# Batches of two rounds, four weight slots and more additions on GpSimd in a DLRM pairwise kernel

## The chip, the cores and the metric

One of the eight cores of a Trainium2 chip runs the kernel, all in fp32. The metric is the device time of one execution in microseconds. Three executions of the kernel before took 1229.26, 1230.88 and 1231.41 us, so its median is 1230.88 us.

## The reference, cut to what matters

There are 2048 samples with 40 categorical fields. Each field has a table of rows of 64 numbers. The 780 pairs of fields have a 64 x 64 matrix each (`param`).

```python
e = stack([tbl_f[ids[:, f]] for f in range(40)], axis=1)       # (2048, 40, 64)
p, q = e[:, rowidx], e[:, colidx]                              # the 780 pairs i < j
z = einsum('bie,fie,bif->bi', p, param, q)                     # (2048, 780): p^T W q for each pair
h = concatenate([z, dense_ctx], axis=1)                        # 780 + 16
h = maximum(h @ W_top1 + b_top1, 0)                            # 512
h = maximum(h @ W_top2 + b_top2, 0)                            # 256
y = h @ W_top3                                                 # (2048, 1)
```

## The kernel before, in words

The batch is worked in four quarters (0 to 3) of 512 samples. Each quarter is a list of 200 jobs; job numbers below count within a quarter.

The embeddings come in by indirect DMA: GpSimd issues one gather per field and 128 samples (L467), eight for a pair of fields. A pair p (0 to 19) is then transposed by TensorE (`transpose_pair`, L639) into `x_ps`, and ScalarE copies it to `q_sb` (L510). SyncE spreads it by DMA into `emb_t` (L423). `pair_position` says ahead of which job TensorE transposes a pair, and `gather_position` behind which job GpSimd issues its gathers. The first two pairs of quarter 0 are picked by matmuls instead (L652).

A job contracts two fields with half of the columns of the matrices of four other fields. On TensorE (`contract`, L668 to L675) it is two matmuls on the two row halves of the array, side by side, each in two passes of 512 columns, into one of three slots of `u` in PSUM. TensorE waits for the product of three jobs before. VectorE multiplies `u` with the other embeddings into one of 22 slots of `prod` (L612 to L623). Four jobs that belong together are a round; at the end of each group of jobs a round has only two (cross and inner). The groups start at jobs 0, 2, 8, 18, 32, 50, 72, 98, 128 and 162 (`START`).

The sum over the 32 or 64 numbers of a product is a matmul with ones, on four 32-column tiles of the array side by side, into `z_ps` (`sum_batch`, L701). A full round has two halves. `added_by` says who adds the second half to the first ahead of the sum: VectorE (L597), a DMA that accumulates, issued by GpSimd (L489, called a fold here), GpSimd itself (L475, two additions for a round), or nobody; then the sum takes both halves, which is four passes instead of two. GpSimd runs its gathers, folds and additions in one order, that of the jobs; the fold behind job j waits until the product of job j is there.

A batch is what is summed in one go: one full round, with a round of two jobs ahead of it where there is one (`make_batches`). It is summed 13 jobs behind its last job (`Z_LAG`), in quarter 0 earlier up to job 50. TensorE does in each step j, in this order: transposes, then pieces of the three dense layers of the quarter before, then the contraction of job j, then sums. TensorE's order is written out in the loop at L728. The dense layers of a quarter run in jobs 13 to 56 of the next.

The matrices come in chunks of five jobs (320 KB) into three slots of `w_sb`, issued by SyncE (L409) once the last job of the chunk that held the slot is contracted, that is, some ten jobs ahead. SyncE issues the spreads of a pair (eight DMAs for two pairs) and these loads in one order too.

Of the kernel before, what the change touches and what calls it, by code (L numbers as in the profile page):

```python
# [16 lines left out]
QUARTERS = 4  # L17
# [11 lines left out]
PICKED = len(FIRST_FIELDS) // 2  # L29
# [13 lines left out]
START = []  # L43
# [4 lines left out]
JOBS = len(JOB_LIST)  # L48
# [3 lines left out]
BY_PAIR = 5  # L52
# [9 lines left out]
def first_of_pair(t, p):  # L62

    return min(n for n in range(JOBS) if job_at(t, n)[1] == p or p % 2 == 0 and job_at(t, n)[1:3] == (p + 1, p // 2))


END = QUARTERS * JOBS
CHUNK = 5
CHUNKS = JOBS // CHUNK
W_SLOTS = 3  # L70
NAT_SLOTS = 8
Q_SLOTS = 6
U_SLOTS = 3
# [3 lines left out]
Z_LAG = 13  # L77
# [6 lines left out]
ROUNDS = []  # L84
# [17 lines left out]
PLACES = place_rounds()  # L102
# [4 lines left out]
def make_batches():  # L107


    out, first = [], 0  # L110
    for n in range(1, len(ROUNDS) + 1):
        if n == len(ROUNDS) or ROUNDS[n - 1][1] == 4 or PLACES[n][0] != PLACES[first][0]:
            out.append((first, n))
            first = n
    return out


BATCHES = make_batches()
NB = len(BATCHES)

# [40 lines left out]
def added_by(t, r):  # L161


    first, jobs, _ = ROUNDS[r]
    if jobs != 4 or t == 0 and first < START[5] or t == QUARTERS - 1 and first >= JOBS - 13:
        return None
    if t > 0 and first < START[4]:
        return "vector"
    if t > 0 and first < START[5]:
        return "dma"  # L170
    i = [m for m in range(len(ROUNDS)) if ROUNDS[m][1] == 4].index(r)
    if i % 3 == 2:

        last = t == QUARTERS - 1
        return "pool" if last or t > 0 and (i // 3) % 2 == 0 else None
    return "dma"


# [36 lines left out]
def pair_position(t, p):  # L215

    G, h = divmod(p, 2)
    if t == 0:
        return first_of_pair(t, p) if G < BY_PAIR else START[G] - 4 + 4 * h
    if p < 10:  # L220
        return t * JOBS + (-14, -10, -9, -5, 0, 3, 7, 11, 23, 24)[p]
    return t * JOBS + START[G] - 12 + 4 * h

GATHER_JOBS = [-116 + 14 * p for p in range(7)] + [-16, -8, 1, 5, 8, 12, 16, 20, 27, 35, 45, 56, 70]


def gather_position(t, p, n):

    if t == 0:
        if p < 13:
            return 0
        return 46 + n if p == 13 else 54 + 10 * (p - 14) + 10 * n // 8

    if t == 1 and p < 7:
        return JOBS - 86 + (82 * p + 82 * n // 8) // 8
    first, last = GATHER_JOBS[p], GATHER_JOBS[p + 1] if p < PAIRS - 1 else JOBS + GATHER_JOBS[0]
    return t * JOBS + first + (last - first) * n // 8


def sum_position(t, b):

    end = batch_end(t, b)
    if t == 0 and end <= START[3]:

        return min(s for s in START if s >= end) - 1
    if t == 0 and end <= START[5]:
        return end - 1 + EARLY_LAG
    return t * JOBS + end - 1 + Z_LAG  # L250


def h1_position(t, m, part):
# [25 lines left out]
def build(nc, tables, ids, ids_first, pick_rows, w_chunks, w1, b1, w2, b2, w3, dense_t, identity, ones_two, ones_four, out):  # L279
    with ExitStack() as ctx:  # L280
# [14 lines left out]
        emb_t = sb("emb_t", [P, QUADS - 1, 2, QB])  # L295
        w_sb = sb("w_sb", [P, W_SLOTS, CHUNK, P])
        prod = sb("prod", [P, PROD_SLOTS, 2, QB])
# [61 lines left out]
        for j in range(END):  # L359
            for t, p in pairs_at[j]:  # L360
                x_number["pair", t, p] = len(x_number)
            for t, m in h1_at[j]:
                x_number["h1", t, m] = len(x_number)
            for t, m in h2_at[j]:
                x_number["h2", t, m] = len(x_number)
            for t in y_at[j]:
                x_number["y", t, 0] = len(x_number)

            assert not any(h1_position(t, m, 0) < j < h1_position(t, m, 1) for t in T for m in range(4)) or not (
                pairs_at[j] or h2_at[j] or y_at[j])  # L370
        gathers_at = {j: [] for j in range(END)}
        for t in T:
            for p in range(PAIRS):
# [2 lines left out]
        sums_at = {j: [] for j in range(END + Z_LAG)}  # L376
# [27 lines left out]
        def _(sp):  # L404
            def load_w(g):
                if g >= W_SLOTS:

                    sp.wait_ge(u_ready, (g - W_SLOTS + 1) * CHUNK)
                sp.dma_start(w_sb[:, g % W_SLOTS, :, :].rearrange("p n m -> p (n m)"), w_chunks[g if g < CHUNKS else CHUNKS + g % CHUNKS]  # L409
# [29 lines left out]
            for j in range(END):  # L439
# [8 lines left out]
                if j == W1_POSITION + 3 * KT:  # L448
# [3 lines left out]
                    sp.dma_start(b2_sb[:], b2).then_inc(mlp_weights_loaded, DMA)  # L452
                g, at = divmod(j, CHUNK)
                if at == CHUNK - 1 and g + W_SLOTS < QUARTERS * CHUNKS:
                    load_w(g + W_SLOTS)
# [171 lines left out]
        def _(pe):  # L627
            def transpose_pair(t, p):
                g = t * PAIRS + p

                if g == PICKED:
                    pe.wait_ge(consts_loaded, 3 * DMA)
                times = g // NAT_SLOTS + (0 if g % NAT_SLOTS < PICKED else 1)
                pe.wait_ge(gathered[g % NAT_SLOTS], times * (2 * BT * DMA))
                n = x_number["pair", t, p]
                if n > 0:
                    pe.wait_ge(x_taken, n)
                for b in range(BT):
                    mm = nc.tensor.transpose(x_ps[:, b * P:b * P + P],  # L639
                                             nat[:, g % NAT_SLOTS, b, :, :].rearrange("p a e -> p (a e)"), ident[:])  # L640
                mm.then_inc(x_ready, 1)
# [36 lines left out]
            def sum_batch(t, b):  # L678
                lo, hi = BATCHES[b]
                pe.wait_ge(prod_ready, t * JOBS + batch_end(t, b))  # L680
                for r in range(lo, hi):
                    if (t, r) in FOLD_DMA:
                        i = FOLD_DMA[t, r]
                        pe.wait_ge(folded[i % FOLD_SEMS], (i // FOLD_SEMS + 1) * DMA)
                    elif (t, r) in FOLD_POOL:
                        pe.wait_ge(pool_folded, FOLD_POOL[t, r] + 1)
                    elif (t, r) in FOLD_VECTOR:
                        pe.wait_ge(vector_folded, FOLD_VECTOR[t, r] + 1)
                z_block = PLACES[lo][0]
                if (lo == 0 or PLACES[lo - 1][0] != z_block) and t * KT + z_block > 0:  # L690
                    pe.wait_ge(z_copied, t * KT + z_block)
                for r in range(lo, hi):
                    row = PLACES[r][1]
                    jobs = ROUND_JOBS[t, r]
                    unit = len(jobs) == 4
                    pattern = four[:, 28 - row:60 - row] if unit else two[:, 30 - row:62 - row]
                    halves = 2 if unit and added_by(t, r) is None else 1
                    for half in range(halves):
                        for a in range(tiles_of(r)):
                            n = jobs[(2 if unit else 1) * (a // 2) + half]  # L700
                            mm = nc.tensor.matmul(z_ps[32 * a:32 * a + 32, :], pattern,  # L701
                                                  prod[:, PROD_SLOT[t * JOBS + n], a % 2, :],
                                                  start=(half == 0 and opens(r, a)),
                                                  stop=(half == halves - 1 and ends(r, a)))
                mm.then_inc(summed, 1)
# [22 lines left out]
            for j in range(END):  # L728
                for t, p in pairs_at[j]:
                    if t == 0 and p < PICKED:  # L730
                        pick_pair(p)
                    else:
                        transpose_pair(t, p)
                for t, m in h1_at[j]:
                    if t == 0 and m == 0:
                        pe.wait_ge(mlp_weights_loaded, (KT + 4) * DMA)
                    if m == 0:
                        pe.wait_ge(z_copied, t * KT + LAST)
                    pe.wait_ge(x_taken, x_number["h1", t, m])
                    first_layer(t, m, x_ps[:], range(4))  # L740
                for t, m in h1_rest_at[j]:
                    first_layer(t, m, x_ps[:], range(4, KT)).then_inc(x_ready, 1)
                for t, m in h2_at[j]:
                    pe.wait_ge(x_taken, x_number["h2", t, m])
                    second_layer(m, x_ps[:]).then_inc(x_ready, 1)
                for t in y_at[j]:
                    pe.wait_ge(x_taken, x_number["y", t, 0])
                    third_layer(x_ps[0:1, :]).then_inc(x_ready, 1)
                contract(*divmod(j, JOBS))
                for t, b in sums_at[j]:  # L750
                    sum_batch(t, b)

            t = QUARTERS - 1
# [94 lines left out]
```

## Time and profile before

| | |
|---|---|
| profiled execution | 1234.41 us |
| its span, first to last instruction | 1232.6 us |
| DVE (VectorE) busy | 993.4 us, 81% |
| POOL (GpSimd) busy | 838.3 us, 68% |
| ACT (ScalarE) busy | 84.6 us, 7% |
| matmul passes of contractions (L673, L675) | 1520 on each row half |
| sums (L701) | 1968 records, four or three side by side |
| gathers (L467), folds (L489), GpSimd additions (L475) | 624, 103, 46 |
| granted TensorE clock, mean | 0.997 |

PE is TensorE's matmuls, PEld its weight loads, DVE VectorE, POOL GpSimd, SP SyncE, ACT ScalarE. L12 is line 12 of the kernel. In a timeline a row has its start and its length in microseconds, the engine, the line, the operation and its tiles, how many were merged, and in brackets the idle time before it and what ended that. Ends of matmuls are modelled, so a pass shows 0.59 us though the next may start before that: starts are what counts. On GpSimd about 0.3 us of issuing, which is not busy time, lies ahead of each gather.

### The profile page before, as it was taken

To read this page: it belongs to the slowest core of one execution; us is meant where nothing else is said; L and a number is where in the kernel's file an instruction comes from. 1 tells how busy PE (TensorE), PEld (TensorE's weight loads), DVE (VectorE), ACT (ScalarE), POOL (GpSimd) and SP (SyncE) were. 2 spreads that over 40 slices of the span, in tenths; PEclk is the share of its full clock that TensorE was granted. 3 is DMA by queue.
4 is the path that set the end of the run, shared out by engine and by line. 5 is a ranking of instruction groups with operands and counts; after the bars stand their busy time and mean duration, and the time that the engine had idled before them with its cause. 6 is when DMAs were issued, how large, how long until landed. Compare 5 with 4: busy or idle time off the path is not lost.

```text
span 1232.6 us, 14813 instructions
## 1 busy us (share of the span) xinstructions
PE 1200.9 (97%) x5848; PEld 422.2 (34%) x5848; DVE 993.4 (81%) x890; ACT 84.6 (7%) x137; POOL 838.3 (68%) x777
## 2 busy tenths in 40 slices
PE   6899899999999999999999999999999998999999
PEld 2333233333333333333333333333333333333333
DVE  6677788998876789989886688999887767999960
ACT  0000000000100000000100100000000010000001
POOL 6777777677777677776887776776787786434420
PEclk9999999999999999999999999999999998999999
DMA  5453999989524999998922799998972398898840
GB/s 143 126 152 105 191 218 205 226 186 219 142 61 111 213 199 208 221 196 195 213 76 74 160 231 203 210 208 180 222 164 64 75 222 184 191 213 187 189 96 0
DMA packets 75494, 205.81 MB, mean 167 GB/s; under 512 B 20074, under 2 KB 20458, under 8 KB 62242
## 3 DMA queue, kind: packets, MB, share of 16 engines
q0 software_dynamic: 34800, 128.50, 53.6%
q1 hardware_dynamic: 39744, 75.20, 19.2%
q10 hardware_dynamic: 882, 1.17, 0.3%
q8 instruction: 47, 0.77, 0.3%
q14 instruction: 21, 0.17, 0.0%
HBM read 77.90 MB, written 0.01 MB: 63 GB/s over the span
## 4 chain that ended last, share of the span: by engine, by line
PE 84%; POOL 7%; DMA 4%; issue 3%; DVE 2%; DVEq 0%; ACT 0%
PE u L673 49%; PE z_ps L701 17%; POOL nat L467 7%; PE x_ps L712 6%; PE x_ps L639 3%; DMA w_sb<-in_w_chunks 3%; PE u L668 3%; PE u L712 2%; PE x_ps L718 2%; DVE prod L612 2%; PE u L675 1%; DMA prod<-prod 1%; PE u L771 1%; PE x_ps L724 0%; DMA ids_sb<-in_ids 0%
## 5 line engine op out<-in xcount | busy, mean ns | idle before, releaser
L612 DVE TENSOR_TENSOR prod<-u,emb_t 128x1024 f32<-128x1024 f32 x720 | 834.1, 1216 | 159.1 <-PE u L675 157.2
L467 POOL DMA_INDIRECT nat<-in_tbl,ids_sb x624 | 628.9, 1008 | 187.7 <-issue 184.0
L673 PE MATMUL u<-q_sb,w_sb 64*128 64x512 f32 x1520 | 731.7, 611 | 13.3 <-ACT q_sb L510 6.9
L675 PE MATMUL u<-q_sb,w_sb 64*128 64x512 f32 x1520 | 732.3, 611 | 0.0
L673 PEld LDWEIGHTS u<-q_sb,w_sb 64*128 64x128 f32 x1520 | 260.1, 186 | 424.3 <-issue 260.8
L675 PEld LDWEIGHTS u<-q_sb,w_sb 64*128 64x128 f32 x1520 | 260.0, 186 | 0.0
L701 PE MATMUL z_ps<-prod,four 128*32 128x512 f32 x1728 | 248.0, 601 | 3.7 <-issue 2.2
L489 POOL DMA_DIRECT2D prod<-prod x103 | 100.4, 975 | 140.8 <-DVE prod L612 140.1
L475 POOL TENSOR_TENSOR prod<-prod 128x1024 f32<-128x1024 f32 x46 | 109.2, 2377 | 14.1 <-DVE prod L612 13.5
L701 PEld LDWEIGHTS z_ps<-prod,four 128*32 128x32 f32 x1728 | 45.5, 108 | 155.8 <-issue 78.3
L510 ACT ACTIVATE q_sb<-x_ps 128x512 f32<-128x512 f32 x80 | 47.9, 599 | 616.5 <-PE x_ps L639 571.5
L712 PE MATMUL x_ps<-z_t,w_sb 128*128 128x512 f32 x168 | 78.5, 607 | 0.0
L639 PEld LDWEIGHTS x_ps<-ident,nat 128*128 128x128 f32 x312 | 32.7, 141 | 60.7 <-issue 59.9
L617 DVE TENSOR_TENSOR prod<-u,q_sb 128x1024 f32<-128x1024 f32 x40 | 48.6, 1215 | 5.1 <-PE u L675 5.1
L639 PE MATMUL x_ps<-ident,nat 128*128 128x128 f32 x312 | 51.2, 287 | 0.0
L621 DVE TENSOR_TENSOR prod<-u,q_sb 64x512 f32<-64x512 f32 x40 | 27.2, 680 | 27.1 <-PE u L670 27.0
L712 PEld LDWEIGHTS x_ps<-z_t,w_sb 128*128 128x128 f32 x168 | 29.9, 189 | 47.6 <-issue 47.6
L701 PE MATMUL z_ps<-prod,two 128*32 128x512 f32 x240 | 42.4, 604 | 2.8 <-DMA prod<-prod 2.8
L668 PE MATMUL u<-q_sb,w_sb 64*128 64x512 f32 x80 | 44.0, 629 | 0.0
L670 PE MATMUL u<-q_sb,w_sb 64*128 64x512 f32 x80 | 44.0, 629 | 0.0
L597 DVE TENSOR_TENSOR prod<-prod 128x2048 f32<-128x2048 f32 x18 | 41.2, 2288 | 0.1
L533 ACT ACTIVATE z_t<-z_ps 128x512 f32<-128x512 f32 (+1 forms) x28 | 16.7, 597 | 295.2 <-PE z_ps L701 295.2
(28 smaller groups left out, 207.6 us busy)
## 6 DMA issues: line engine op xcount, KB each, us to landing
prod<-prod POOLq DMA_DIRECT2D x103, 1024.0 KB, 9.5
w_sb<-in_w_chunks SPq DMA_DIRECT2D x160, 320.0 KB
emb_t<-q_sb SPq DMA_DIRECT2D x288, 64.0 KB
nat<-in_tbl,ids_sb POOLq DMA_INDIRECT x624
w_sb<-in_w SPq DMA_DIRECT2D x7, 256.0 KB
z_t<-in_ids_first SPq DMA_DIRECT2D x4, 256.0 KB, 6.3
h<-in_tbl ACTq DMA_DIRECT2D x4, 224.0 KB
w_sb<-in_w SPq DMA_DIRECT2D x1, 512.0 KB
```

Source lines behind the costliest of these rows:

```text
L467: nc.gpsimd.indirect_dma_start(out=nat[:, g % NAT_SLOTS, b, f, :], out_offset=None, in_=tables[2 * p + f], in_offset=bass.IndirectOffsetOn ...
L475: return nc.gpsimd.tensor_tensor(prod[:, PROD_SLOT[low], :, :], prod[:, PROD_SLOT[low], :, :], prod[:, PROD_SLOT[high], :, :], ALU.add)
L489: nc.gpsimd.dma_start(prod[:, low:low + 2, :, :], prod[:, high:high + 2, :, :], accum_op=ALU.add).then_inc(folded[FOLD_DMA[fold] % FOLD_SE ...
L510: nc.scalar.activation(q_sb[:, q_slot(t, p), :], x_ps[:], ACT.Copy).then_inc(x_taken, 1)
L612: nc.vector.tensor_tensor(prod[:, slot, :, :], u[:, j % U_SLOTS, :, :], emb_t[:, g, half:half + 1, :].to_broadcast([P, 2, QB]), ALU.mult). ...
L617: nc.vector.tensor_tensor(prod[:, slot, :, :], u[:, j % U_SLOTS, :, :], q_sb[:, s:s + 1, :].to_broadcast([P, 2, QB]), ALU.mult).then_inc(p ...
L639: mm = nc.tensor.transpose(x_ps[:, b * P:b * P + P], nat[:, g % NAT_SLOTS, b, :, :].rearrange("p a e -> p (a e)"), ident[:])
L668: nc.tensor.matmul(u[:, j % U_SLOTS, 1, :], w[0:E, :], q_sb[0:E, q_slot(t, p), :], start=True, stop=True)
L673: nc.tensor.matmul(u[:, j % U_SLOTS, 0, :], w[0:E, :], q_sb[0:E, q_slot(t, p), :], start=True, stop=True)
L675: nc.tensor.matmul(u[:, j % U_SLOTS, 1, :], w[E:P, :], q_sb[E:P, q_slot(t, p), :], start=True, stop=True).then_inc(u_ready, 1)
L701: mm = nc.tensor.matmul(z_ps[32 * a:32 * a + 32, :], pattern, prod[:, PROD_SLOT[t * JOBS + n], a % 2, :], start=(half == 0 and opens(r, a) ...
L712: mm = nc.tensor.matmul(to, w1_sb[:, k, m * P:m * P + P], z_t[:, k, :], start=(k == 0), stop=(k == LAST))
```

## The change: what it does

Six edits, made together:

1. Chunks of four jobs (256 KB) in four slots, instead of five jobs in three slots.
2. A batch that begins in jobs 8 to 97 takes two full rounds (with the rounds of two jobs between them) unless a block of `z_t` ends. Such a batch is summed 11 jobs behind its last job, if the last two of its rounds before the end are full; other batches keep 13. There are 38 batches in a quarter instead of 47.
3. In quarters 1 and 2 GpSimd adds every third full round of jobs 50 to 161; before it added every sixth full round of jobs 50 to 199 there. It has 29 such rounds instead of 23. Nobody adds those of jobs 162 to 199 now in these quarters.
4. In quarter 0 pairs 3, 5, 7 and 9 are transposed one job earlier, and pairs 4, 6 and 8 right behind the contraction of the job before, ahead of the sum there, instead of behind it.
5. Gathers of quarters 1 to 3 are issued up to six jobs earlier.
6. In quarter 0 the eight gathers of pair 13 are issued every second job instead of every job.

```diff
-CHUNK = 5
+CHUNK = 4
-W_SLOTS = 3
+W_SLOTS = 4
...
     for n in range(1, len(ROUNDS) + 1):
-        if n == len(ROUNDS) or ROUNDS[n - 1][1] == 4 or PLACES[n][0] != PLACES[first][0]:
+        full = sum(jobs == 4 for _, jobs, _ in ROUNDS[first:n])
+        if (n == len(ROUNDS) or PLACES[n][0] != PLACES[first][0]
+                or full == (2 if START[2] <= ROUNDS[first][0] < START[7] else 1)):
...
     if i % 3 == 2:
 
-        last = t == QUARTERS - 1
-        return "pool" if last or t > 0 and (i // 3) % 2 == 0 else None
+        return "pool" if t == QUARTERS - 1 or t > 0 and first < START[9] else None
     return "dma"
...
     if t == 0:
+        if p % 2 and PICKED < p < 2 * BY_PAIR:
+
+            return first_of_pair(t, p) - 1
         return first_of_pair(t, p) if G < BY_PAIR else START[G] - 4 + 4 * h
...
-GATHER_JOBS = [-116 + 14 * p for p in range(7)] + [-16, -8, 1, 5, 8, 12, 16, 20, 27, 35, 45, 56, 70]
+GATHER_JOBS = [-116 + 27 * p // 2 for p in range(7)] + [-22, -13, -5, 1, 5, 9, 13, 17, 24, 33, 43, 55, 69]
...
-        return 46 + n if p == 13 else 54 + 10 * (p - 14) + 10 * n // 8
+        return 46 + 2 * n if p == 13 else 54 + 10 * (p - 14) + 10 * n // 8
...
-    return t * JOBS + end - 1 + Z_LAG
+    lo, hi = BATCHES[b]
+    return t * JOBS + end - 1 + Z_LAG - (2 if hi - lo > 1 and ROUNDS[hi - 2][1] == 4 else 0)
...
+        pairs_behind = {j: [(0, p) for p in range(2 * PICKED, 2 * BY_PAIR, 2) if pair_position(0, p) == j + 1]
+                        for j in range(END)}
...
-                    else:
+                    elif j == 0 or (t, p) not in pairs_behind[j - 1]:
                         transpose_pair(t, p)
...
                 contract(*divmod(j, JOBS))
-                for t, b in sums_at[j]:
+                for t, b in sums_at[j][:-1]:
+                    sum_batch(t, b)
+                for t, p in pairs_behind[j]:
+                    transpose_pair(t, p)
+                for t, b in sums_at[j][-1:]:
                     sum_batch(t, b)
```

## Rows read from the trace of the kernel before

**Rows 1.** Page, busy time of each engine, share of the span, instructions.

```profile
PE 1200.9 (97%) x5848; PEld 422.2 (34%) x5848; DVE 993.4 (81%) x890; ACT 84.6 (7%) x137; POOL 838.3 (68%) x777
```

**Rows 2.** Waits: engine, line, waited for; us in total, times, longest.

```profile
PEld u L673 <- DMA w_sb<-in_w_chunks: 10.1, 6, 4.8
...
PE u L673 <- ACT q_sb L510: 6.9, 9, 0.8
...
PE u L673 <- DMA w_sb<-in_w_chunks: 6.0, 3, 3.9
...
PEld x_ps L639 <- DMA nat<-in_tbl,ids_sb: 0.8, 1, 0.8
```

**Rows 3.** Timeline of TensorE, quarter 2, jobs 108 to 114.

```profile
779.86 0.59 PE L673 MATMUL u<-q_sb,w_sb 64*128 64x512 f32 x1
...
781.38 0.69 PE L673 MATMUL u<-q_sb,w_sb 64*128 64x512 f32 x1
...
781.91 0.59 PE L673 MATMUL u<-q_sb,w_sb 64*128 64x512 f32 x1
...
786.63 0.59 PE L673 MATMUL u<-q_sb,w_sb 64*128 64x512 f32 x1
```

**Rows 4.** Timeline of TensorE, quarter 2, jobs 70 and 71.

```profile
731.01 0.59 PE L673 MATMUL u<-q_sb,w_sb 64*128 64x512 f32 x1
...
733.42 0.69 PE L668 MATMUL u<-q_sb,w_sb 64*128 64x512 f32 x1
```

**Rows 5.** Timeline, quarter 0, jobs 24 to 31: TensorE and VectorE.

```profile
66.70 0.66 PE L673 MATMUL u<-q_sb,w_sb 64*128 64x512 f32 x1 [0.78 <-ACT q_sb L510]
...
67.86 6.88 DVE L612 TENSOR_TENSOR prod<-u,emb_t 128x1024 f32<-128x1024 f32 x6 [0.33 <-PE u L675]
...
74.20 0.59 PE L668 MATMUL u<-q_sb,w_sb 64*128 64x512 f32 x1
```

**Rows 6.** Timeline of TensorE, job 75 of quarter 3.

```profile
1035.59 1.22 PE L673 MATMUL u<-q_sb,w_sb 64*128 64x512 f32 x1 [3.91 <-DMA w_sb<-in_w_chunks]
```

**Rows 7.** Stretches: us, busy time of PE, PEld, DVE, ACT, POOL; PEclk, DMA share, GB/s.

```profile
511.70:554.30 42.60, 42.60 (x224) 14.58 (x222) 39.43 (x36) 1.79 (x3) 31.26 (x30) 1.00 0.92 197
...
1027.90:1066.60 38.70, 34.79 (x170) 12.41 (x168) 30.51 (x28) 1.80 (x3) 22.40 (x18) 0.91 0.85 191
...
1103.70:1145.40 41.70, 41.70 (x218) 14.33 (x216) 39.47 (x36) 1.80 (x3) 17.07 (x12) 1.00 0.89 189
```

**Rows 8.** Timeline, quarter 2, jobs 35 to 49: VectorE, GpSimd and TensorE.

```profile
677.60 4.62 DVE L612 TENSOR_TENSOR prod<-u,emb_t 128x1024 f32<-128x1024 f32 x4 [1.68 <-PE u L675]
...
690.21 1.01 POOL L489 DMA_DIRECT2D prod<-prod  x1
...
697.10 0.59 PE L673 MATMUL u<-q_sb,w_sb 64*128 64x512 f32 x1
...
698.55 1.06 PE L701 MATMUL z_ps<-prod,four 128*32 128x512 f32 x8 [0.85 <-issue]
```

**Rows 9.** Line L489, the folds: time from issue to landing.

```profile
DMA to landing us min/median/max: 7.7/9.5/11.7
```

**Rows 10.** GpSimd's groups in the first 110 us: count, busy us, mean ns, idle before.

```profile
L467 POOL DMA_INDIRECT nat<-in_tbl,ids_sb x86 | 81.6, 949 | 28.4 <-issue 25.9 <-DMA ids_sb<-in_ids 2.5
```

**Rows 11.** Chain of waits of quarter 0 (start us, us, what) where GpSimd's queue ends.

```profile
122.98 8.31 DMA prod<-prod
```

**Rows 12.** Timeline of quarter 0: TensorE's transposes and sums, GpSimd's folds.

```profile
106.66 0.65 PE L639 MATMUL x_ps<-ident,nat 128*128 128x128 f32 x4
...
149.29 1.06 PE L701 MATMUL z_ps<-prod,four 128*32 128x512 f32 x8 [0.62 <-issue]
...
153.87 1.01 POOL L489 DMA_DIRECT2D prod<-prod  x1
```

**Rows 13.** GpSimd's groups in jobs 128 to 161 of quarter 1.

```profile
L489 POOL DMA_DIRECT2D prod<-prod x6 | 5.9, 987 | 5.5 <-DVE prod L612 5.5
L475 POOL TENSOR_TENSOR prod<-prod 128x1024 f32<-128x1024 f32 x2 | 4.9, 2432 | 0.0
```

## The prediction

> **What bounds the kernel now.** I read the page's busy times first. TensorE is busy for 1200.9 of 1232.6 us; VectorE for 81%, GpSimd for 68% [rows 1]. The list of waits then has little that stops TensorE: weights 6.0 us on its matmuls (the 10.1 on its weight loads are partly the same time), copies of transposed pairs 6.9 us in nine waits [rows 2]. So the price of each piece of TensorE's work decides, and I read it from starts in the timeline. A pass follows a pass after 0.43 us, so a job takes 0.86. Where one folded round is summed in between, the next job's first pass starts 1.52 us after the last one, and its second 0.53 later [rows 3]: 1.52 - 0.43 + 0.10 = 1.19 us, of which two passes are 0.86 and 0.34 is the change of the array's shape to and fro. Two rounds in one go, or one that nobody added, leave 2.41 [rows 4], so two passes more cost 0.86 to 0.89.
>
> Next to it stands VectorE. Six products in a row take 6.88 us and one 1.21, so one follows another after 1.13 us [rows 5]. TensorE may be three jobs ahead. Four jobs fit. A run of six takes 781.38 to 786.63 = 5.25 us [rows 3] instead of 0.53 + 10 x 0.43 = 4.8, so it waits 0.4; a run of eight takes 7.50 [rows 5] instead of 6.5 and waits 1.0. That is 0.27 a job beyond four and a half, VectorE's 1.13 less TensorE's 0.86.
>
> **The change part by part.** The sum is against the profiled execution, 1234.4 us.
>
> *A, additions.* By `added_by`, rounds 54, 80, 106, 132 and 156 of quarters 1 and 2 get GpSimd's additions, 170 and 194 lose theirs: three rounds fewer per quarter take four passes. 6 x 0.86 = -5.2 us. The trace has the same difference: jobs 128 to 161 take 42.60 us in quarter 1, where one sum in that stretch has an unadded round, and 41.70 in quarter 3, where none has [rows 7].
>
> *B, fewer interludes.* Nine per quarter go. One of them stands beside the second layer, where TensorE changes shape anyway; I count it at nothing. 8 x 0.34 x 3 quarters = -8.2 us (quarter 0 is in F).
>
> *C, longer runs.* From job 50 on, a later quarter has sums behind jobs 50, 58, 68, 74, 80, 90, 98, 104 and 114, and transposes or layers ahead of 56, 60, 64, 86 and 90. That leaves runs of 5 (51-55), 6 (69-74), 6 (75-80), 5 (81-85), 8 (91-98), 6 (99-104) and 10 (105-114); transposes break the rest. At 0.27 a job they wait 0.1 + 0.4 + 0.4 + 0.1 + 1.0 + 0.4 + 1.5 = 4.0 us, less 0.4 for 109-114, there already: 3.6 x 3 = +10.8 us. Bounds: 0, if VectorE is always idle enough, and twice it, if each run starts with VectorE behind. I take the middle, as both rows agree on the slope.
>
> *D, weights.* Job 75 waits in all three later quarters: 3.9 us in quarter 3 and 2.1 in the other two [rows 2, 6]. After the long wait the pass took 1.22 us instead of 0.69, at a granted clock of 0.91 over that stretch [rows 6, 7], so for a while TensorE ran at the lower of its two levels, 1.2 GHz; I count 2.0 us for it. A load will be issued twelve jobs ahead instead of ten, 2 x 1.25 = 2.5 us earlier, and behind job 63 rather than 64, so ahead of a pair's spreads on SyncE's queue, not behind them. -8.0 us; bounds -8.3 and 0. Forty more loads are issued; SyncE, which only issues, hides that, and were it late the load behind it would be, by one issue.
>
> *E, the late fold.* In quarter 2 the product of job 35 is done at 678.8, but GpSimd comes to its fold at 690.2; the sum behind job 48 starts 1.45 us after the last pass instead of 0.53 [rows 8]. Quarter 3 repeats it. Gathers that start six jobs earlier, one round's additions (194) less and a sum two jobs later take it away: -1.7 us, 0 to -1.8.
>
> *F, quarter 0.* Seven of the nine copies of 0.77 us [rows 2] would be hidden by edit 4, and eight interludes go. But this quarter hangs on GpSimd: a gather every 1.25 us (949 ns and 0.30 of issue) [rows 10]; 96 of them lie ahead of the fold at 122.98 [rows 11], so from 3.0 us on. One transpose already waits for its gather [rows 2]. Pair 11, the tenth gathered, is issued by 3.0 + 80 x 1.25 = 103.0 us and transposed at 106.7 [rows 12]. So up to job 50 under 3 us can be won. With edit 6 that fold stands behind 92, at 118. The third still lands about 149, which the sum at 149.3 waited for [rows 12]. The fold at 153.9 [rows 12] is then summed two jobs sooner, behind job 90; with 9.5 us [rows 9] it lands at 163.4. TensorE would be there at 149.3 + 2.8 for the six passes behind job 80 + 9.8 for ten jobs = 161.9, so it waits 1.5 us. The long runs 81-90, 99-104 and 105-114 add 3.4 us of VectorE. I take +1, between -2 (the whole head start kept) and +3.
>
> *G, folds closer to their sums, and a fuller GpSimd.* A product ends 2.4 us after its job's first pass when VectorE is free (66.70 to 67.86 + 1.21 in [rows 5]) and a job later when it is not; I take 3.2 us to the fold's issue. It lands 7.7, 9.5 or at most 11.7 us later [rows 9]. At lag 11 the sum comes about 14.5 us behind (twelve jobs, at 1.2): 1.8 us to spare at the median, -0.4 at worst, and an addition of 2.4 us ahead of it in the queue eats that. In jobs 128 to 161 of quarters 1 and 2 GpSimd waits 5.5 us for VectorE now [rows 13]. It gets four more additions, 4 x 2.4 = 9.7, and a gather: about 5.5 us of backlog by job 161, against 14 jobs x 1.24 - 3.2 - 9.5 = 4.7 us to spare at lag 13. I take 1.5 us each in quarters 1 and 2 and 0.3 in quarter 3, which gathers nothing ahead: +3.3; bounds 0 and 15 (rival 2).
>
> Sum: -5.2 - 8.2 + 10.8 - 8.0 - 1.7 + 1 + 3.3 = -8.0, so 1226.4 us. The profiled execution is 3.5 us over the median of the timed ones. Quarter 3's weights cost it some 5 us more than the other quarters' did, so I take the surplus to be that wait, saved here in full, and leave 1226.4 as it is. Were the surplus spread over everything, it would be 1223.
>
> **The rivals.** 1. TensorE alone sets the time: neither VectorE nor GpSimd answers. Then C and G fall away, F becomes -7 x 0.77 - 8 x 0.34 = -8.1, and the sum is -5.2 - 8.2 - 8.0 - 1.7 - 8.1 = -31: 1203. For it speaks the 97%; against it the run of eight that waited 1.0 us and the transpose that waited for its gather. The Trainium skill, TensorEngine Tiling (Array Packing), Tiling Modes, says that a change of tiling mode drains TensorE; by that rule alone every interlude saved is won, which is this rival. The 0.34 us agree with a drain; the runs of six and eight show what the rule does not count.
>
> 2. GpSimd becomes the bound in jobs 72 to 161 of quarters 1 and 2 (slower). Its backlog shows fully at the sums: 5.5 us at the end of each, and 2 us at the sums behind 90 and 98, 7.5 x 2 = 15 instead of 3.3. That gives 1238. It decides where folds are issued over 3 us behind their products around jobs 110 to 155. For it: 5.5 us of room against 9.7 of additions. Against it: jobs 162 to 199 lose two rounds and clear it, and quarter 3 bears the same additions now.
>
> 3. Nothing comes of the weights: loads of 256 KB land as late, since DMA is busy at 0.85 to 0.92 [rows 7], or the timed runs never had the long wait. Without D: 1234.4, or 1230.9 on the scale of the median; no change.
>
> **How the numbers follow.** Forecast (1222 to 1230) 0.48, of which 0.06 lie within 0.2% of before, about what a measurement of this kernel can tell from no change; rival 1, 0.09; rival 2, 0.20; rival 3, 0.23. Faster 0.42 + 0.09 = 0.51, same 0.06 + 0.23 = 0.29, slower 0.20. The range leaves out rival 1 and the worse half of rival 2: 1217 to 1236; with C at its lower bound the sum is 1215.6, with C at twice its size 1237.2, so it nearly holds these too.
>
> **What would show it.** A: 48 records of sums fewer, eight for each of six rounds. B and C: gaps of 2.4 us where two of 1.5 were, and runs 91-98 and 105-114 that wait 1.0 and 1.5 us. D: no wait of TensorE for weights, clock 1.00 around job 75. E: no gap over 0.53 ahead of the sum behind job 50. F: quarter 0 at most 2 us shorter than now. G: waits of sums for folds behind 90 and 98, under 2 us. I am wrong if long runs wait for nothing, or if sums wait for folds over 3 us at a time.

## The result, and the profile after

The changed kernel takes 1235.42 us (median of six runs, 1234.81 to 1236.31) beside 1230.26 us (1229.26 to 1231.41) for the kernel before. The ratio is 1.0041, 95% interval 1.0029 to 1.0054. It was forecast at 1226.4 and faster; it is slower by 5.2 us. The profiled execution took 1236.31 us, 1.9 more than that of before.

Every engine's busy time moved as the change says, and TensorE's share even rose to 98%. Page of the kernel after, busy time, answering to [rows 1]:

```profile
PE 1203.7 (98%) x5800; PEld 419.3 (34%) x5800; DVE 991.0 (80%) x890; ACT 84.5 (7%) x137; POOL 867.6 (70%) x789
```

TensorE has 48 records fewer, as forecast, yet is busy 2.8 us longer: a pass is drawn 0.59 us long or more where the next may start after 0.43, so a wait of up to 0.16 us a pass counts as busy, and a pace that VectorE sets hides in this number. Waits in the kernel after, VectorE's on sums and TensorE's (columns as in [rows 2]):

```profile
DVE prod L621 <- PE z_ps L710: 27.5, 8, 5.6
...
PE x_ps L648 <- DMA nat<-in_tbl,ids_sb: 5.5, 4, 2.7
...
PE z_ps L710 <- DMA prod<-prod: 3.4, 4, 2.6
...
PE u L682 <- ACT q_sb L519: 1.5, 2, 0.8
PE u L682 <- DVE prod L621: 1.4, 4, 0.4
...
PE u L682 <- DMA w_sb<-in_w_chunks: 0.5, 1, 0.5
```

Of the 6.0 us for weights and the 6.9 for copies [rows 2] little is left. Sums wait for folds a little longer than in the kernel before, which had one such wait, in quarter 0:

```profile
PE z_ps L701 <- DMA prod<-prod: 2.8, 1, 2.8
```

New, but for 0.8 us on a weight load [rows 2], are transposes that wait for gathers and, in the first row of the list above, VectorE waiting for sums, which it never did before.

A run is a row of contractions with nothing between them. The run of ten, jobs 105 to 114 of quarter 2, answers to [rows 3]. Timeline of TensorE (last pass of job 104, the sum, first two passes of job 105, last pass of job 114):

```profile
781.03 0.59 PE L682 MATMUL u<-q_sb,w_sb 64*128 64x512 f32 x1
...
781.58 1.06 PE L710 MATMUL z_ps<-prod,four 128*32 128x512 f32 x8
...
782.58 0.69 PE L682 MATMUL u<-q_sb,w_sb 64*128 64x512 f32 x1
...
783.11 0.59 PE L682 MATMUL u<-q_sb,w_sb 64*128 64x512 f32 x1
...
792.35 0.59 PE L682 MATMUL u<-q_sb,w_sb 64*128 64x512 f32 x1
```

782.58 to 792.35 are 9.77 us where 0.53 + 18 x 0.43 = 8.3 would do: 1.5 us of waiting, none of it in the list of waits. I therefore counted it from starts: inside a run, whatever a pass starts later than 0.43 us behind the one before it (0.53 for a run's second). By quarter, in us:

| waits inside runs | q0 | q1 | q2 | q3 |
|---|---|---|---|---|
| before | 6.4 | 1.6 | 1.6 | 4.3 (2.7 of it passes at the lowered clock, [rows 7]) |
| after | 10.6 | 7.3 | 9.3 | 7.2 |

The run with the lowered clock, jobs 75 to 78 of quarter 3, waits for nothing in quarters 1 and 2, and its passes start 0.85 us apart, so all of its 2.7 us is the clock's. In quarter 2 of the kernel after, 0.8 us is a wait for weights.

Stretches of the kernel after (columns as in [rows 7]): jobs 128 to 161 of quarter 1, a stall at the start of quarter 1, jobs 69 to 90 and 128 to 161 of quarter 3. The first and the last window begin 0.7 and 1.1 us ahead of job 128 and are as long as these jobs take by their starts:

```profile
515.70:557.50 41.80, 41.71 (x216) 14.28 (x214) 39.41 (x36) 1.79 (x3) 36.29 (x32) 1.00 0.91 202
318.50:324.60 6.10, 3.49 (x16) 0.95 (x12) 2.71 (x3) 0.00 (x0) 4.64 (x5) 0.74 0.85 205
1030.70:1059.00 28.30, 28.04 (x145) 9.56 (x142) 25.32 (x23) 1.79 (x3) 19.46 (x15) 1.00 0.92 204
1104.20:1146.00 41.80, 41.71 (x218) 14.31 (x214) 39.50 (x37) 1.79 (x3) 16.62 (x11) 1.00 0.89 192
```

Quarter 1 now needs the 41.8 us that quarter 3 needs, and around job 75 of quarter 3 the clock is 1.00: terms A and D. The stall of the second row had no term. Timeline of the kernel after there, GpSimd's fold of the round that ends with job 193 of quarter 0, then TensorE:

```profile
310.72 1.02 POOL L498 DMA_DIRECT2D prod<-prod  x1
...
318.52 0.59 PE L682 MATMUL u<-q_sb,w_sb 64*128 64x512 f32 x1
...
321.73 1.93 PE L710 MATMUL z_ps<-prod,four 128*32 128x512 f32 x8 [2.61 <-DMA prod<-prod]
323.59 1.11 PE L648 MATMUL x_ps<-ident,nat 128*128 128x128 f32 x4
324.64 0.77 PE L677 MATMUL u<-q_sb,w_sb 64*128 64x512 f32 x1
```

The sum starts 3.2 us after the last pass instead of 0.53, and behind the pause the passes run slower (1.93 us for a sum that takes 1.06 elsewhere; granted clock 0.74 over the stretch). Quarter 1 loses 4.4 us in its first eight jobs.

### The profile page after: what moved, and what is told of

Same layout as the page of the kernel before. It is cut to its first block, busy times and chain, and to the rows that moved or that the text cites. A ratio compares the mean times of both kernels' runs of the same rounds, so it can differ in the third digit from the quotient of the medians.

```text
span 1234.3 us, 14740 instructions
## 1 busy us (share of the span) xinstructions
PE 1203.7 (98%) x5800; PEld 419.3 (34%) x5800; DVE 991.0 (80%) x890; ACT 84.5 (7%) x137; POOL 867.6 (70%) x789
## 4 chain that ended last, share of the span: by engine, by line
PE 70%; POOL 16%; DVE 5%; DMA 5%; issue 4%; DVEq 0%; ACT 0%
PE u L682 39%; PE z_ps L710 15%; POOL nat L476 11%; PE x_ps L721 6%; DVE prod L621 4%; DMA prod<-prod 4%; POOL prod L484 3%; PE x_ps L648 3%; PE u L721 2%; PE u L677 2%; PE x_ps L727 2%; POOL prod L498 2%; DMA w_sb<-in_w_chunks 1%; PE u L684 1%; PE u L784 1%
## 5 line engine op out<-in xcount | busy, mean ns | idle before, releaser
L682 PE MATMUL u<-q_sb,w_sb 64*128 64x512 f32 x1520 | 739.7, 612 | 6.7 <-ACT q_sb L519 1.5
L684 PE MATMUL u<-q_sb,w_sb 64*128 64x512 f32 x1520 | 740.7, 613 | 0.0
L682 PEld LDWEIGHTS u<-q_sb,w_sb 64*128 64x128 f32 x1520 | 254.4, 186 | 434.3 <-issue 263.8
L684 PEld LDWEIGHTS u<-q_sb,w_sb 64*128 64x128 f32 x1520 | 253.7, 186 | 0.0
L710 PE MATMUL z_ps<-prod,four 128*32 128x512 f32 x1680 | 238.0, 603 | 4.9 <-DMA prod<-prod 3.4
L484 POOL TENSOR_TENSOR prod<-prod 128x1024 f32<-128x1024 f32 x58 | 138.5, 2392 | 15.0 <-DVE prod L621 14.7
L626 DVE TENSOR_TENSOR prod<-u,q_sb 128x1024 f32<-128x1024 f32 x40 | 48.7, 1217 | 3.9 <-PE u L684 3.9
L677 PE MATMUL u<-q_sb,w_sb 64*128 64x512 f32 x80 | 43.8, 628 | 0.0
L679 PE MATMUL u<-q_sb,w_sb 64*128 64x512 f32 x80 | 43.8, 628 | 0.0
```

The costliest lines, as they stand in the source:

```text
L484: return nc.gpsimd.tensor_tensor(prod[:, PROD_SLOT[low], :, :], prod[:, PROD_SLOT[low], :, :], prod[:, PROD_SLOT[high], :, :], ALU.add)
L626: nc.vector.tensor_tensor(prod[:, slot, :, :], u[:, j % U_SLOTS, :, :], q_sb[:, s:s + 1, :].to_broadcast([P, 2, QB]), ALU.mult).then_inc(p ...
L677: nc.tensor.matmul(u[:, j % U_SLOTS, 1, :], w[0:E, :], q_sb[0:E, q_slot(t, p), :], start=True, stop=True)
L682: nc.tensor.matmul(u[:, j % U_SLOTS, 0, :], w[0:E, :], q_sb[0:E, q_slot(t, p), :], start=True, stop=True)
L684: nc.tensor.matmul(u[:, j % U_SLOTS, 1, :], w[E:P, :], q_sb[E:P, q_slot(t, p), :], start=True, stop=True).then_inc(u_ready, 1)
```

## The experiments

Each kernel was timed beside the kernel before, whose median lay between 1228.6 and 1231.4 us from one session to the next; so ratios decide, each with its 95% interval. Edits are numbered as in the list of changes. A trace is of one execution, which can lie some us from its kernel's median.

**e1, edit 2 alone**

```diff
 before
...
+                or full == (2 if START[2] <= ROUNDS[first][0] < START[7] else 1)):
...
+    return t * JOBS + end - 1 + Z_LAG - (2 if hi - lo > 1 and ROUNDS[hi - 2][1] == 4 else 0)
```

> The kernel before with edit 2 alone (two rounds a batch, 11 jobs behind). Theory V (longer runs of contractions wait for VectorE, about 5 us more in each of quarters 1 to 3 and 4 in quarter 0, against 2.7 us of interludes saved in each): slower by 6 to 11 us, 1236 to 1241 us; the waits inside runs grow from 14 to about 30 us, and sums wait for folds no more than now. Rival P (the loss is GpSimd's and the folds', from edits 3 and 5): two rounds a batch save their interludes, 1220 to 1228 us; or, if the lag of 11 is the trouble, sums wait for folds over 5 us in all while runs don't wait.

1244.3 us, ratio 1.0113 (1.0091 to 1.0135). Waits inside runs are 10.1, 6.9, 8.3 and 6.9 us, and sums wait 8.1 us for folds. The batches alone cost 12.9 us, more than the whole change does and more than I had expected: sums wait for folds, which I had put at no more than before.

**e2, the change without edit 2**

```diff
 after
...
-                or full == (2 if START[2] <= ROUNDS[first][0] < START[7] else 1)):
+        if n == len(ROUNDS) or ROUNDS[n - 1][1] == 4 or PLACES[n][0] != PLACES[first][0]:
```

> The changed kernel with edit 2 undone (one full round a batch, 13 jobs behind), all else as changed. V: the long runs go, so 6 to 11 us faster than the changed kernel, 1224 to 1229 us, and faster than before. P: the stall at the start of quarter 1 and a fuller GpSimd stay, 1233 to 1240 us.

1229.4 us, ratio 0.9987 (0.9976 to 0.9999). Waits inside runs fall to 7.0, 2.9, 1.7 and 1.9 us. The batches are most of the loss, but the rest wins less than forecast, and the time is just above the range expected: the first eight jobs of quarter 1 still take 12.9 us instead of 10.5.

**e3, edit 1 alone**

```diff
 before
-CHUNK = 5
+CHUNK = 4
...
-W_SLOTS = 3
+W_SLOTS = 4
```

> The kernel before with edit 1 alone (chunks of four jobs in four slots). If loads issued twelve jobs ahead remove the waits at job 75: no wait of TensorE for weights over 1 us, 2 to 4 us faster, 1226 to 1228 us (the timed runs seem to have waits of 1 to 2 us each, not the 6 us of the profiled one). If smaller loads land as late: no change, 1229 to 1231 us.

1225.69 us, ratio 0.9964 (0.9949 to 0.9978); its trace has no wait for weights, and its span is 7.9 us shorter than that of the profiled kernel before. By their starts jobs 72 to 89 are shorter by 1.1, 1.1 and 6.1 us in quarters 1 to 3, so term D held, and the late sum behind job 48 [rows 8] is mostly gone too. In the medians the gain is less, 4 to 6 us.

**e4, edit 5 alone**

```diff
 before
-GATHER_JOBS = [-116 + 14 * p for p in range(7)] + [-16, -8, 1, 5, 8, 12, 16, 20, 27, 35, 45, 56, 70]
+GATHER_JOBS = [-116 + 27 * p // 2 for p in range(7)] + [-22, -13, -5, 1, 5, 9, 13, 17, 24, 33, 43, 55, 69]
```

> The kernel before with edit 5 alone (gathers of quarters 1 to 3 up to six jobs earlier). If the gathers ahead of the folds of jobs 189 and 193 of quarter 0 make the sum behind job 6 of quarter 1 late, as the trace of the changed kernel has it: that stall (3 to 4 us) appears, the waits ahead of the sum behind job 48 of quarters 2 and 3 (1.7 us) go, 1231 to 1234 us. Rival: the stall belongs to the faster TensorE of the changed kernel and does not appear: 1228 to 1230 us.

1231.87 us, ratio 1.0008 (0.9995 to 1.0021). The late sums behind job 48 are gone (0.9 us each in quarters 2 and 3), but at the start of quarter 1 two sums wait for their folds and 2.6 us go. Nothing is won.

**e5 and e6, VectorE made faster, without and with edit 2**

From job 64 of quarter 0 on these two kernels leave out a quarter of the columns of every unit and cross product, so that VectorE needs 0.96 us for a product instead of 1.22. TensorE, the additions, folds, gathers and loads do all that they did.

```diff
 before (e5), before with edit 2 (e6)
...
+                    cols = QB if j < 64 else 3 * QB // 4
-                        prod[:, slot, :, :], u[:, j % U_SLOTS, :, :],
+                        prod[:, slot, :, 0:cols], u[:, j % U_SLOTS, :, 0:cols],
...
```

> The kernel before, but from job 64 of quarter 0 on VectorE forms three quarters of each unit and cross product (384 of the 512 columns); the rest of the buffer keeps old values. TensorE, the additions, folds, gathers and weights do what they did. This is the base for the next run, with a VectorE that needs about 0.9 us a job (1.22 x 0.75) and so no longer sets the pace of a run (1.07 us a job on TensorE). Theory V (inside runs TensorE waits for VectorE alone): of the 14 us of waits inside the runs of the profiled kernel before, about 4 lie in jobs 0 to 63 of quarter 0 or at the lowered clock; the other 8 to 10 go: 1219 to 1224 us beside 1231. Theory F (TensorE is held by folds, weights and gathers, VectorE only happens to be late then): the freed time is waited for elsewhere, 1228 to 1231 us.

> The same shortened products (three quarters of the columns from job 64 of quarter 0 on) with the batches of two rounds, edit 2 alone, on top. With full products these batches cost 12.9 us (1244.3 beside 1231.4). Theory V: the some 18 us of added waits inside longer runs are VectorE's pace and go; what the 32 interludes less give (8.2 us) stays, against it stand at most the 8 us for which sums waited for folds in jobs 50 to 72: between 8 us faster and 1 us slower than the kernel with shortened products and single batches, likeliest 4 faster. Theory F (merged sums, 11 jobs behind, wait for folds, and buffers come free too late): still 8 to 13 us slower than that kernel.

e5: 1223.56 us, ratio 0.9952 (0.9934 to 0.9969). e6: 1225.22 us, ratio 0.9966 (0.9951 to 0.9981). Waits inside runs of quarters 1 to 3 fall to 0.3, 0.4 and 0.3 us in e5 and to 0.6, 1.2 and 0.6 in e6. The same run of ten in e6, first pass and last:

```profile
779.65 0.69 PE L678 MATMUL u<-q_sb,w_sb 64*128 64x512 f32 x1
...
787.91 0.59 PE L678 MATMUL u<-q_sb,w_sb 64*128 64x512 f32 x1
```

8.26 us, the 8.3 worked out above: with shorter products the run waits for nothing. Edit 2 costs 12.9 us with full products and 1.7 with short ones. That is outside the range expected, 8 us faster to 1 slower. TensorE waits for e5,

```profile
PE u L675 <- DMA w_sb<-in_w_chunks: 3.0, 3, 1.4
PE z_ps L703 <- DMA prod<-prod: 2.6, 1, 2.6
```

and for e6:

```profile
PE z_ps L706 <- DMA prod<-prod: 10.9, 5, 4.0
...
PE u L678 <- DMA w_sb<-in_w_chunks: 4.6, 3, 2.6
```

8.3 us more for folds and 1.6 more for weights stand against the 8.2 us of interludes (a sum between two runs, with its two changes of the array's shape) that edit 2 saves. These waits are no account of the 1.7 us, though: the profiled execution of e6 took 1230.5 us, 5.3 over its median, and the spans of the two traces differ by 8.0 us. What the medians show is that 11 of the 12.9 us go with VectorE's time, so most of the cost is VectorE's (theory V). Folds come on top: in e1 and e6, where GpSimd adds only every sixth round, sums at lag 11 wait for them 8.1 and 10.9 us.

**e7, the change without edit 5**

```diff
 after
+GATHER_JOBS = [-116 + 14 * p for p in range(7)] + [-16, -8, 1, 5, 8, 12, 16, 20, 27, 35, 45, 56, 70]
```

> The kernel after, with edit 5 undone (gathers where the kernel before has them). Theory G (the 4.4 us stall at the start of quarter 1 comes from the gathers that stand ahead of the last folds of quarter 0): it goes, and the waits behind job 50 (1.7 us in all) come back: 1232 to 1233.5 us beside 1235.4. Rival (the stall comes from the additions that GpSimd now has to do, or from the batches): the stall stays, and the waits behind job 50 come on top: 1236 to 1238 us.

1231.89 us, ratio 1.0011 (1.0000 to 1.0022). TensorE there, last pass of job 6 and the sum behind it:

```profile
317.92 0.59 PE L682 MATMUL u<-q_sb,w_sb 64*128 64x512 f32 x1
...
318.44 1.06 PE L710 MATMUL z_ps<-prod,four 128*32 128x512 f32 x8
```

No stall, because GpSimd issues the fold 6.5 us earlier than in the kernel after (310.72), as fewer of the next quarter's gathers stand ahead of it:

```profile
304.21 1.02 POOL L498 DMA_DIRECT2D prod<-prod  x1
```

Theory G holds.

**e8, edits 1 and 3** (the expectations from here on number GpSimd's additions 4; in the list of changes they are edit 3)

```diff
 before with CHUNK = 4, W_SLOTS = 4
+        return "pool" if t == QUARTERS - 1 or t > 0 and first < START[9] else None
```

> The kernel before with edits 1 and 4 alone: weights in four slots of four jobs, GpSimd adds the third rounds of jobs 50 to 162. Weights alone gave 1225.7 us. Theory P (each addition spares TensorE four sum passes, 0.43 us of an interlude; 12 additions, 5.2 us): 1220 to 1222 us. Rival (GpSimd comes late with the folds behind its 2.4 us additions, and the sums wait for them): 1225 to 1229 us.

1221.52 us, ratio 0.9932 (0.9915 to 0.9949): faster than both kernels. By starts four stretches in each of quarters 1 and 2, jobs 50 to 71, 90 to 97, 115 to 127 and 128 to 161, are shorter than in e3 by 0.86 us, and jobs 8 to 17 of the quarters behind, with the sum of a round that lost its addition, are longer by as much: term A, -5.2 us. The span is 5.3 us shorter, but that it agrees so well is luck: other differences between the two traces, new waits for weights of 1.5 us among them, happen to cancel.

**e9, edits 1, 3, 4 and 6** (the new order of quarter 0, edits 4 and 6, is called edit 6 in the expectation)

```diff
 after with edits 2 and 5 undone
...
-                or full == (2 if START[2] <= ROUNDS[first][0] < START[7] else 1)):
...
-GATHER_JOBS = [-116 + 27 * p // 2 for p in range(7)] + [-22, -13, -5, 1, 5, 9, 13, 17, 24, 33, 43, 55, 69]
...
```

> The kernel after with the batches and the gathers of edits 2 and 5 undone: weights, GpSimd's additions and the new order of quarter 0 (edit 6: transposes of the second pairs one job earlier, behind the run, and the gathers of the pair 13 spread by two jobs). Beside weights and additions alone it differs by edit 6 only. Forecast's step F: about 1 us dearer, 1221 to 1224. Rival: the waits of quarter 0 that the kernel after shows (x_ps for gathers, 5.5 us) are edit 6's and cost their full length: 1225 to 1228 us.

1222.73 us, ratio 0.9929 (0.9903 to 0.9956); not told apart from e8 by its ratio. In the trace quarter 1 begins at 312.1 us, 1.8 later than in e8; but it begins at 310.0 in e2, which has edits 4 and 6 too, and between 310.3 and 310.9 in e3, e8, e11 and e12, which don't. So term F, about 1 us dearer, is not contradicted and not shown either; and the longer runs of quarter 0, which F counts, aren't in this kernel.

**e10, e8 with batches of two rounds in jobs 8 to 31 only**

```diff
 e8
...
+                or full == (2 if START[2] <= ROUNDS[first][0] < START[4] else 1)):
...
```

> Weights and additions (1221.5 us) with batches of two rounds in jobs 8 to 31 of each quarter alone. There the two layers, h, break the runs into three jobs or fewer. Theory V (a merged batch pays where the longer run that it leaves stays under four jobs or so): the interludes that go are won, 1.2 us a quarter as the trace of the kernel after shows between jobs 8 and 32 of quarters 1 to 3, less 0.8 for the product of job 33 if it still waits: 1217 to 1220.5 us. Rival (merging costs wherever it stands, through sums that hold product buffers longer or wait for folds): 1222 to 1226 us.

1222.59 us, ratio 0.9936 (0.9910 to 0.9961): nothing won, against 1217 to 1220.5 expected. By its starts each of quarters 1 to 3 gains 1.2 us on e8 between jobs 18 and 32 and loses 1.4 to 1.5 between 32 and 50. There VectorE stands still, the products of job 32 and of 33 onward in quarter 2 of e10:

```profile
668.38 1.22 DVE L614 TENSOR_TENSOR prod<-u,emb_t 128x1024 f32<-128x1024 f32 x1
675.24 6.88 DVE L614 TENSOR_TENSOR prod<-u,emb_t 128x1024 f32<-128x1024 f32 x6 [5.64 <-PE z_ps L703]
```

In the kernel after these are three of the eight waits of 27.5 us shown above. The slot of job 33's product still holds job 12's, which the batch of jobs 12 to 21 gives back only with its sum behind job 34. The run 35 to 37 then starts with VectorE two products behind and waits 0.8 us.

**e11, e8 with the later part of edit 5**

```diff
 e8
+GATHER_JOBS = [-116 + 14 * p for p in range(7)] + [-16, -8, 0, 4, 7, 11, 14, 17, 24, 33, 43, 55, 69]
```

> Weights and additions (1221.5 us) with the gathers of edit 5 except those of the pairs 7 to 9 of a quarter, which stay where the kernel before has them (16 and 8 jobs ahead of the quarter's start, and at it). Theory G (edit 5's loss comes from the gathers ahead of the last folds of a quarter alone; its gain is the waits behind job 50): no stall at the start of quarter 1, waits behind job 50 gone: 1219 to 1221 us. Rival (those waits are hidden by edits 1 and 4 already, or the gathers come late elsewhere): 1221 to 1224 us.

1221.41 us, ratio 0.9927 (0.9901 to 0.9952), the same as e8: in e8 the late sum of quarter 2 and 3 is gone already, so there was nothing to win. Nor was anything lost: the first eight jobs of quarter 1 take 10.5 us. Here pairs 14 to 19 are gathered as in edit 5, pairs 9 to 13 one or two jobs earlier than before, and pairs 0 to 8, which stand around the seam of two quarters, as before; the stall needs those of edit 5.

**e12, e8 with GpSimd's additions up to job 199**

```diff
 e8
+        return "pool" if t > 0 else None
```

> Weights and additions (1221.5 us) with GpSimd adding the third rounds of jobs 162 to 199 of quarters 1 and 2 as well. Theory P (0.43 us of TensorE for each addition, some 2 to 4 more of them): 1219.5 to 1221 us. Rival (in these jobs GpSimd has the gathers of the next quarter, and sums there wait for a late addition or fold): 1222 to 1226 us.

1232.67 us, ratio 1.0011 (0.9995 to 1.0027), 11 us dearer than e8 and dearer than either figure expected. In quarter 2 of e12, the last pass of job 48, the sum behind it, and the fold of jobs 32 to 35 that it needs:

```profile
694.06 0.59 PE L672 MATMUL u<-q_sb,w_sb 64*128 64x512 f32 x1
...
700.38 1.08 PE L700 MATMUL z_ps<-prod,four 128*32 128x512 f32 x4 [5.72 <-issue]
```

```profile
692.14 1.01 POOL L488 DMA_DIRECT2D prod<-prod  x1
```

The same fold in e8:

```profile
681.59 1.01 POOL L488 DMA_DIRECT2D prod<-prod  x1
```

GpSimd has no room between job 162 of one quarter and job 50 of the next: three rounds more in each of quarters 1 and 2 come out as 7.7 and 8.2 us lost in jobs 32 to 50 of the quarters behind them.

**e13 and e14, the batch of jobs 12 to 21 summed two jobs earlier, in e10 and in the kernel after**

```diff
-    return t * JOBS + end - 1 + Z_LAG - (2 if hi - lo > 1 and ROUNDS[hi - 2][1] == 4 else 0)
+    return t * JOBS + end - 1 + Z_LAG - (2 if sum(ROUNDS[r][1] == 4 for r in range(lo, hi)) == 2 else 0)
```

> The run before this one with batches in jobs 8 to 31 (1222.6 us) won 1.2 us a quarter between jobs 18 and 32 of quarters 1 to 3 and lost 1.4 between 32 and 50. Here the batch of the jobs 12 to 21 is summed behind job 32 instead of 34, and nothing else differs. Theory S (the product of job 33 goes to the buffer of job 12, which this batch holds until its sum; VectorE waits 5.6 us for it and the run 35 to 37 starts with VectorE behind): the 1.4 us go, 1218 to 1220 us. Rival (what was lost behind job 32 is the length of the runs there or a late fold): 1222 to 1223 us, the product of job 33 in time but the run 35 to 37 still with a wait of 0.8.

> The kernel after (1235.4 us), with batches of two full rounds and a round of two jobs between them summed two jobs earlier (behind jobs 32 and 112 instead of 34 and 114 of each quarter). Theory S: VectorE's products of jobs 33 and 114 no longer wait for the sum, 1.2 to 1.4 us a quarter for job 33 and little for job 114, which has a short run behind it: 1230 to 1232.5 us. Rival (in the kernel after the lost time lies in the length of the runs alone): 1234.5 to 1236 us.

e13: 1220.31 us, ratio 0.9933 (0.9919 to 0.9947). e14: 1234.02 us, ratio 1.0042 (1.0028 to 1.0057). The products of jobs 32, 33 and from 34 on in e13:

```profile
667.12 1.23 DVE L614 TENSOR_TENSOR prod<-u,emb_t 128x1024 f32<-128x1024 f32 x1
670.39 1.23 DVE L614 TENSOR_TENSOR prod<-u,emb_t 128x1024 f32<-128x1024 f32 x1 [2.04 <-PE u L677]
674.16 8.01 DVE L614 TENSOR_TENSOR prod<-u,emb_t 128x1024 f32<-128x1024 f32 x7 [2.54 <-PE u L677]
```

VectorE waits only for contractions now, and in both traces jobs 32 to 50 of quarters 1 to 3 are shorter by 0.96 us each, so the held slot is shown to cost that much. In all it is some 3 us, near what these timings can tell: by its ratio e13 is not told apart from e8 or e10, nor e14 from the kernel after, whose time I had expected it to undercut by 3 us or more. Job 114 stays open: the earlier sum also shortens its run from ten jobs to eight.

## Why the prediction was wrong, step by step

The medians of e3, e8, e9, e7 and the kernel after add the edits one by one: 1225.7, 1221.5, 1222.7, 1231.9, 1235.4 (ratios 0.9964, 0.9932, 0.9929, 1.0011, 1.0041).

**The step that failed is C, the waits of longer runs for VectorE.** The mechanism was right and e5 and e6 show it; the term was mis-sized. 10.8 us were forecast, and the traces show some 18. Between before and after, quarters 1 to 3 have 19.0 us more of waits inside runs (23.8 less 4.8, the lowered clock taken out), 18.2 without the one wait for weights; e9 and e7, which differ in the batches alone, give 16.6. The seven runs I listed wait 14.6 us, 13.4 more than there was. 91-98 and 105-114 wait 0.94 and 1.47, as worked out, but 75-80 waits 0.6 where I had 0.4: in quarter 1 it starts at 448.75 us, when VectorE is at the products of jobs 72 to 74 until 450.17. Run 69-74 of quarter 2 waits 1.2 us longer than in the other two, since VectorE had stood 2.9 us for a slot that is free only behind the sum of job 68. The other 5 us are in runs that I took as free: 35-40 (0.9 a quarter, the held slot), 64-68 (0.5; five jobs, and missing from my list) and 86-89 (0.3). I counted a run from its length alone and began it with VectorE idle; and I looked at what a later sum does to TensorE, not at whose slot it holds. The bound that I gave, 21.6, had this very reason, "if each run starts with VectorE behind", and the truth lies nearer to it than to my middle.

**G and E: the earlier gathers.** I priced only what they win (E, -1.7) and looked for late folds behind jobs 90 to 161. E happened, but e3 and e8 have nearly all of it without edit 5. The price stood where I had not looked, at the last folds of quarter 0, which 6.5 us more of the next quarter's gathers now precede: 4.4 us at the start of quarter 1, the seam between the two quarters. Another 0.8 us at the start of quarter 2 is a wait for weights whose cause stays open. Edit 5 is the step from e7 to the kernel after: +3.5 us, where I had forecast -1.7. The late sums that G priced at 3.3 are hardly there: behind jobs 90 and 98 no gap is over 0.2 us longer than its rounds take, and apart from the seam late sums cost some 0.7 us, in jobs 128 to 161 of quarter 2 and 162 to 199 of quarter 1.

**What held.** A: -5.2 forecast, -5.2 by starts between e3 and e8, -4.2 in their medians. B: interludes cost 0.34 us still and eight a quarter went (7.9 us by the gaps). D: 1226.4 was what the weights alone should leave of the profiled execution; e3's took 1226.45, the late sum included. Without waits for weights jobs 72 to 89 take 22.63 us in each of quarters 1 to 3 of e8, 8.9 us less in all than before: the lowered clock cost more than the 2.0 us that I counted. F: +1 forecast, +0.9 between the traces of before and after, no more than quarter 0 varies from trace to trace; transposes wait for gathers as said.

The sum, again against the profiled execution, in the order A to F, then the two stalls and G: -5.2 - 7.9 + 18.2 - 8.9 - 1.7 + 0.9 + 5.2 + 0.7 = +1.3, and the spans of the two traces differ by 1.7. That is 9.3 us worse than the forecast -8.0: 7.4 of C and 5.2 of the stalls, less 2.6 of G, 0.9 of D and small change. The medians differ by more, 5.2 us, since the profiled execution of before lies 4.2 over its median and that of after 0.9 over its own. That the timed runs of before often lack the long wait for weights would explain it, and those timed beside e3 scatter over 6 us where e3's scatter over 1.2; but no trace of a run without the wait shows it.

Rival 1 fell with C; rival 3 fell with e3. Rival 2 gave 1238, near the time, but for another reason: GpSimd's additions cost nothing where edit 3 put them (e8), though e12 shows that three rounds more a quarter do what it said, elsewhere.

## What to carry to other kernels

Where a second engine is nearly as slow per step as the first, the short pauses of the first are the second's time to catch up: taking them out gives back at most what the second engine does not need, so price a longer run by the second engine's backlog at its start, slots held by later consumers included. A queue that serves two purposes is judged at every point that the moved work passes, above all at the seam between two stages. And edits made together should be timed one by one: two that won here (more buffers for a load that was late, work moved to an engine that had room) take 0.7% off by themselves (e8, 1221.5 us), while all six together lose.

## What the runs showed of the hardware

A pause of TensorE can cost more than its length. Behind the wait of 2.6 us at the start of quarter 1 the sum's eight records took 1.93 us instead of 1.06 and four transposes 1.11 instead of 0.66, with the granted clock at 0.74 over 6.1 us: 4.4 us lost for 2.7 of waiting, as in [rows 6, 7]. Not every pause does: around the wait of 2.8 us for a fold in quarter 0 of the kernel before, from 130 to 136 us, the granted clock is 1.00.

A gather that GpSimd begins while VectorE adds two SBUF buffers lasts beyond that addition's end. Timelines of the kernel after, quarter 2, VectorE and then GpSimd:

```profile
650.12 2.29 DVE L606 TENSOR_TENSOR prod<-prod 128x2048 f32<-128x2048 f32 x1
```

```profile
650.48 2.75 POOL L476 DMA_INDIRECT nat<-in_tbl,ids_sb  x1 [0.30 <-issue]
```

In the kernel after this holds for all 18 additions: the gather begun beside one takes 1.89 to 3.03 us and ends 0.81 or 0.82 us behind the addition, while the 12 that began ahead of it or with it take 0.94. The Trainium skill, GPSIMD Engine Reference, Specifications, names contention with VectorE instructions that have two SBUF inputs; these rows agree. VectorE's products, with one input in PSUM, leave the gathers beside them at 0.94 to 1.07.
